# Elementwise work of a chunked delta rule, moved from VectorE to GpSimd and ScalarE

## The edit

All of it lies in the delta rule. The masks are no longer multiplied straight out of PSUM on VectorE: ScalarE copies the products out, and GpSimd multiplies the copies by three masks. The products with the masks in the decay stage, the scaled queries, the squares, the norm weight and the gate of the output stage, and the scaled keys of the state update go to GpSimd. In the levels the squarings wait for their own group and no longer for the last one, and every odd group adds `xkbw` by a product with the identity on TensorE, from where ScalarE copies it.

```diff
                                     start=True, stop=True)
                 mm_tok = ("pe2", p.cnt["pe2"])
 
-                @p.step("vector", waits=[mm_tok], inc="dv2")
+                @p.step("scalar", waits=[mm_tok], inc="ac2")
                 def _(e, h=h, bank=bank):
+                    return e.copy(out=Gl[:, h * 128:(h + 1) * 128], in_=bank[:, 0:128])
+
+                @p.step("scalar", inc="ac2")
+                def _(e, h=h, bank=bank):
+                    return e.copy(out=Qu[:, h * 128:(h + 1) * 128], in_=bank[:, 128:256])
+                gev_tok = ("ac2", p.cnt["ac2"])
+                pe_free[h % 2] = gev_tok
+
+                @p.step("gpsimd", waits=[gev_tok], inc="po2")
+                def _(e, h=h):
+                    return e.tensor_mul(out=Gu[:, h * 128:(h + 1) * 128],
+                                        in0=Gl[:, h * 128:(h + 1) * 128],
+                                        in1=maskUs[:, :])
+
+                @p.step("gpsimd", inc="po2")
+                def _(e, h=h):
+                    return e.tensor_mul(out=Qu[:, h * 128:(h + 1) * 128],
+                                        in0=Qu[:, h * 128:(h + 1) * 128],
+                                        in1=maskUi[:, :])
+
+                @p.step("gpsimd", inc="po2")
+                def _(e, h=h):
                     return e.tensor_mul(out=Gl[:, h * 128:(h + 1) * 128],
-                                        in0=bank[:, 0:128], in1=maskL[:, :])
-
-                @p.step("vector", inc="dv2")
-                def _(e, h=h, bank=bank):
-                    return e.tensor_mul(out=Gu[:, h * 128:(h + 1) * 128],
-                                        in0=bank[:, 0:128], in1=maskUs[:, :])
-
-                @p.step("vector", inc="dv2")
-                def _(e, h=h, bank=bank):
-                    return e.tensor_mul(out=Qu[:, h * 128:(h + 1) * 128],
-                                        in0=bank[:, 128:256], in1=maskUi[:, :])
-                pe_free[h % 2] = ("dv2", p.cnt["dv2"])
-            gmask_tok = ("dv2", p.cnt["dv2"])
+                                        in0=Gl[:, h * 128:(h + 1) * 128],
+                                        in1=maskL[:, :])
+            gmask_tok = ("po2", p.cnt["po2"])
 
             etypes = [(Aw, LU1, RU2, Gl), (ATw, LU2, RU1, Gu),
...
                     if comb is not None:
-                        @p.step("vector", waits=[ex_tok, gmask_tok], inc="dv2")
+                        @p.step("gpsimd", waits=[ex_tok, gmask_tok], inc="po2")
                         def _(e, wide=wide, comb=comb, gq=gq):
                             cb = comb[:, gq * 256:(gq + 1) * 256] \
                                 .rearrange("p (h o t) -> p h o t", o=1, t=128) \
...
             Tping = [ATw, ATw2]
-            sqA_tok = {0: None}
-            sqT_tok = {0: None}
+            sA_prev = [None] * 8
+            sT_prev = [None] * 8
...
                 for gq in range(8):
                     bA = next_bank() if lev < 6 else None
                     bT = next_bank()
-                    gsl = slice(gq * 512, (gq + 1) * 512)
-                    @p.step("tensor", waits=[sqA_tok.get(lev - 1), sqT_tok.get(lev - 1),
+                    @p.step("tensor", waits=[sA_prev[gq], sT_prev[gq],
                                              None if bA is None else bankf[id(bA)],
                                              bankf[id(bT)]] +
-                                            (ap_tok if lev == 1 else []),
+                                            ([ap_tok[gq]] if lev == 1 else []),
                             inc="pe2")
                     def _(e, gq=gq, lev=lev, bA=bA, bT=bT, half=half):
                         inst = None
...
                                           in_=bA[:, :])
                         sA_t.append(("ac2", p.cnt["ac2"]))
                         bankf[id(bA)] = sA_t[-1]
+                    else:
+                        sA_t.append(None)
                     @p.step("vector", waits=[t_sq], inc="dv2")
                     def _(e, gq=gq, bT=bT, half=half):
                         return e.tensor_copy(out=Tping[half][:, gq * 512:(gq + 1) * 512],
                                              in_=bT[:, :])
                     sT_t.append(("dv2", p.cnt["dv2"]))
                     bankf[id(bT)] = sT_t[-1]
-                sqA_tok[lev] = sA_t[-1] if sA_t else None
-                sqT_tok[lev] = sT_t[-1]
+                sA_prev = sA_t
+                sT_prev = sT_t
 
                 napt = []
                 for gq in range(8):
                     b = next_bank()
+                    use_ident = (gq % 2 == 1)
                     @p.step("tensor", waits=[sT_t[gq], ap_tok[gq], bankf[id(b)]],
                             inc="pe2")
-                    def _(e, gq=gq, b=b, half=half):
+                    def _(e, gq=gq, b=b, half=half, use_ident=use_ident):
                         inst = None
                         for i in range(4):
                             hp = gq * 4 + i
-                            inst = e.matmul(
-                                b[:, i * 128:(i + 1) * 128],
-                                Tping[half][:, hp * 128:(hp + 1) * 128],
-                                xkbw[:, gq * 512 + i * 128:gq * 512 + (i + 1) * 128],
-                                start=True, stop=True)
+                            sl = slice(i * 128, (i + 1) * 128)
+                            xs = xkbw[:, gq * 512 + i * 128:gq * 512 + (i + 1) * 128]
+                            if use_ident:
+                                e.matmul(b[:, sl], identb[:, :], xs,
+                                         start=True, stop=False)
+                                inst = e.matmul(b[:, sl],
+                                                Tping[half][:, hp * 128:(hp + 1) * 128],
+                                                xs, start=False, stop=True)
+                            else:
+                                inst = e.matmul(b[:, sl],
+                                                Tping[half][:, hp * 128:(hp + 1) * 128],
+                                                xs, start=True, stop=True)
                         return inst
                     t_ap = ("pe2", p.cnt["pe2"])
 
-                    @p.step("vector", waits=[t_ap], inc="dv2")
-                    def _(e, gq=gq, b=b):
-                        s = xkbw[:, gq * 512:(gq + 1) * 512]
-                        return e.tensor_add(out=s, in0=b[:, :], in1=s)
-                    bankf[id(b)] = ("dv2", p.cnt["dv2"])
+                    if use_ident:
+                        @p.step("scalar", waits=[t_ap], inc="ac2")
+                        def _(e, gq=gq, b=b):
+                            return e.copy(out=xkbw[:, gq * 512:(gq + 1) * 512],
+                                          in_=b[:, :])
+                        bankf[id(b)] = ("ac2", p.cnt["ac2"])
+                    else:
+                        @p.step("vector", waits=[t_ap], inc="dv2")
+                        def _(e, gq=gq, b=b):
+                            s = xkbw[:, gq * 512:(gq + 1) * 512]
+                            return e.tensor_add(out=s, in0=b[:, :], in1=s)
+                        bankf[id(b)] = ("dv2", p.cnt["dv2"])
                     napt.append(bankf[id(b)])
                 ap_tok = napt
...
                 qscL = Lqsc[gq % 2]
                 obfL = Lobf[gq % 2]
                 rofL, robL = Lrof[gq % 2], Lrob[gq % 2]
-                @p.step("vector", waits=[ew_tok, ew_ac, ld[("qf", ch)],
-                                         wv.get(("oq", gq % 2))], inc="dv2")
+                @p.step("gpsimd", waits=[ew_tok, ew_ac, ld[("qf", ch)],
+                                         wv.get(("oq", gq % 2))], inc="po2")
                 def _(e, gq=gq, par=par, qscL=qscL):
                     inst = None
                     for i in range(4):
                                             in0=qf[par][:, h * 128:(h + 1) * 128],
                                             in1=R3w[:, hp * 128:(hp + 1) * 128])
                     return inst
-                t_qsc = ("dv2", p.cnt["dv2"])
+                t_qsc = ("po2", p.cnt["po2"])
 
                 @p.step("tensor", waits=[t_qsc, ap_tok[gq], bankf[id(b)]], inc="pe2")
                 def _(e, gq=gq, b=b, qscL=qscL):
...
                     return e.copy(out=obfL[:, :], in_=b[:, :])
                 t_obf = ("ac2", p.cnt["ac2"])
 
-                @p.step("vector", waits=[t_obf], inc="dv2")
+                @p.step("gpsimd", waits=[t_obf], inc="po2")
                 def _(e, obfL=obfL, qscL=qscL):
                     return e.tensor_mul(out=qscL[:, :], in0=obfL[:, :], in1=obfL[:, :])
-                t_osq = ("dv2", p.cnt["dv2"])
+                t_osq = ("po2", p.cnt["po2"])
 
                 @p.step("tensor", waits=[t_osq], inc="pe2")
                 def _(e, b=b, qscL=qscL):
...
                 @p.step("vector", waits=[t_rrep, ld[("zf", ch)]], inc="dv2")
```

(23 more changed lines are left out.)

## The program it belongs to

```python
def step(S, inp):
    q_t, k_t, v_t, b_t, d_t = inp
    Sk = jnp.einsum('bhi,bhipj->bhpj', k_t, S)
    dv = b_t[..., None] * (v_t - Sk)
    upd = jnp.einsum('bhi,bhpj->bhipj', k_t, dv)
    S = S * d_t[:, :, None, :, None] + upd
    o = jnp.einsum('bhi,bhipj->bhpj', q_t, S)
    return (S, o)
S_final, outs = jax.lax.scan(step, S0, (qT, kT, vT, bT, dT))
...
rms = jax.lax.rsqrt(jnp.mean(out * out, axis=-1, keepdims=True) + EPS_RMS)
out = out * rms * norm_w
out = out.reshape(Bq, Tq, VD) * jax.nn.silu(z)
```

## The kernel as it stood

| what | value |
|---|---|
| median of 3 runs | 12014.31 us (11991.74 to 12199.77) |
| the profiled execution's own time | 12135.94 us |
| its span on the slowest core | 12134.4 us |
| busy: TensorE, VectorE, ScalarE, GpSimd | 49%, 43%, 18%, 4% of the span |
| chain that ended last: VectorE, TensorE, DMA, ScalarE | 33%, 30%, 17%, 10% |
| one chunk, from one state update to the next (4512.4 to 4833.5 us) | 321.1 us |

### One profiled run, no edit

One profiled execution on the slowest core, in us unless ns is written; L12 is line 12 of the kernel. 1 busy time (PEld: TensorE's weight loads), 2 busy tenths in 40 slices (PEclk: granted clock), 3 DMA queues, 4 the chain that ended last, 5 costly groups with the idle time before them and its releaser, 6 DMA issues.

```text
span 12134.4 us, 99797 instructions; the slowest of 8 cores (11966.3 to 12134.4 us)
## 1 busy us (share of the span) xinstructions
PE 5899.1 (49%) x30786; PEld 2881.9 (24%) x30786; DVE 5158.9 (43%) x9080; ACT 2134.1 (18%) x3597; POOL 480.8 (4%) x393
## 2 busy tenths in 40 slices
PE   5877655333333333333333333770565762676762
PEld 2333222122222222222222221320222320222320
DVE  2555677655555566555555553223010113110103
ACT  0111111222222222222222220000222220212120
POOL 0000111000000000000000000000000000000000
PEclk9999877655555555555555556995888985777765
DMA  4333222100000000000000003434434333434331
GB/s 84 84 83 84 68 57 57 32 17 18 18 18 18 18 17 8 17 17 19 19 18 19 18 15 84 75 70 114 51 47 53 41 45 75 51 35 49 35 45 54
DMA packets 917109, 529.54 MB, mean 44 GB/s; under 512 B 627694, under 2 KB 824430, under 8 KB 916590
## 3 DMA queue, kind: packets, MB, share of 16 engines
q0 software_dynamic: 366160, 201.61, 12.9%
q1 hardware_dynamic: 456990, 254.42, 7.9%
q10 hardware_dynamic: 93440, 67.12, 2.5%
HBM read 537.77 MB, written 117.44 MB: 54 GB/s over the span
## 4 chain that ended last, share of the span: by engine, by line
DVE 33%; PE 30%; DMA 17%; ACT 10%; issue 7%; DVEq 1%; ACTq 0%; SPq 0%; POOL 0%; POOLq 0%
PE p34u L1698 9%; PE p34d L1749 8%; DMA dnf<-downT 4%; DVE xkbw L1190 4%; PE pq L343 4%; PE p25y L1454 4%; DVE acc L411 3%; DVE ATw L1163 3%; DVE Etmp L1012 3%; DMA wf<-wqkvT 2%; ACT upb L1684 2%; DMA wf<-wzT 2%; DMA xr<-x1f_s 2%; DVE wbuf L328 1%; DMA zf<-zsil_s 1%
## 5 line engine op out<-in xcount | busy, mean ns | idle before, releaser
L343 PE MATMUL pq<-xTb,wbuf 128*128 128x512 bf16 x6144 | 1468.0, 404 | 728.2 <-DVE wbuf L328 528.5
L1759 DVE TENSOR_TENSOR y<-y,p34d 128x512 f32<-128x512 f32 x512 | 352.3, 688 | 2756.3 <-PE p34d L1749 2756.3
L1749 PE MATMUL p34d<-h1g,dnb 128*128 128x512 bf16 x4096 | 992.9, 411 | 657.7 <-ACT dnb L1725 657.7
L1698 PE MATMUL p34u<-x1b,upb 128*128 128x512 bf16 x4096 | 1064.6, 426 | 509.4 <-ACT upb L1684 509.4
L343 PEld LDWEIGHTS pq<-xTb,wbuf 128*128 128x128 bf16 x6144 | 624.8, 103 | 1570.9 <-issue 941.3
L1749 PEld LDWEIGHTS p34d<-h1g,dnb 128*128 128x128 bf16 x4096 | 424.3, 104 | 1226.2 <-issue 949.9
L1698 PEld LDWEIGHTS p34u<-x1b,upb 128*128 128x128 bf16 x4096 | 430.2, 107 | 1142.2 <-issue 853.1
L328 DVE CAST wbuf<-wf 128x2048 bf16<-128x2048 f32 x96 | 220.1, 2293 | 804.1 <-DMA wf<-wqkvT 557.4
L355 ACT COPY qrow<-pq 128x512 f32<-128x512 f32 x384 | 224.8, 585 | 1895.2 <-PE pq L343 1870.3
L1454 PE MATMUL p25y<-ogr,wo 128*128 128x512 bf16 x2048 | 482.3, 396 | 76.3 <-DMA wo<-woutT 76.3
L1708 ACT ACTIVATE h1g<-p34u,upsc 128x512 bf16<-128x512 f32 x256 | 175.9, 687 | 1858.5 <-PE p34u L1698 1858.5
(11 more groups left out here) (409 smaller groups left out, 9508.1 us busy)
## 6 DMA issues: line engine op xcount, KB each, us to landing
wf<-wqkvT SPq DMA_DIRECT2D x64, 1024.0 KB, 7.8
upf<-upT POOLq DMA_DIRECT2D x128, 512.0 KB, 7.6
dnf<-downT POOLq DMA_DIRECT2D x128, 512.0 KB, 5.1
qkvc_s<-obuf SPq DMA_DIRECT2D x64, 512.0 KB, 3.6
wf<-wzT SPq DMA_DIRECT2D x32, 1024.0 KB, 7.0
zsil_s<-obuf SPq DMA_DIRECT2D x32, 512.0 KB, 3.5
zf<-zsil_s ACTq DMA_DIRECT2D x16, 1024.0 KB, 12.0
og_s<-ogb SPq DMA_DIRECT2D x16, 1024.0 KB, 6.2
```

What stands on the lines that cost most here:

```text
L343: inst = e.matmul(pq[ts][:, :], wbuf[par][:, cc * 128:(cc + 1) * 128], xTb[:, cc * T + ts * 512: cc * T + (ts + 1) * 512], start=(cc == 0) ...
L1698: inst = e.matmul(bank[:, :], upb[:, cc * 128:(cc + 1) * 128], x1b[:, cc * TH + st2 * 512:cc * TH + (st2 + 1) * 512], start=(cc == 0), sto ...
L1749: inst = e.matmul(bank[:, :], dnb8[:, k8 * HID + cc * 128:k8 * HID + (cc + 1) * 128], h1g[:, k8 * TH + st2 * 512:k8 * TH + (st2 + 1) * 512 ...
L1759: return e.tensor_add(out=y2[:, cc * TH + st2 * 512:cc * TH + (st2 + 1) * 512], in0=y2[:, cc * TH + st2 * 512:cc * TH + (st2 + 1) * 512], ...
```

## Timing with the edit

The kernel now needs 2.4% less time.

| | before | after |
|---|---|---|
| median of 10 runs | 12081.83 us (11991.74 to 12199.77) | 11850.00 us (11747.11 to 12218.48) |
| profiled execution's own time | 12135.94 us | 11761.69 us |
| its span | 12134.4 us | 11760.1 us |
| busy: TensorE, VectorE, ScalarE, GpSimd | 49%, 43%, 18%, 4% | 48%, 36%, 21%, 19% |

The ratio of after to before is 0.9762, with a 95% interval of 0.972 to 0.9805: the kernel is 2.4% faster, and the interval just includes a gain of less than 2%. Medians and ratio differ a little because the ratio leaves out executions in which one half of the chip ran at a lower clock.

A forecast was written before the change was run, and what follows sets the result against it. The prediction took the length of serial loops through VectorE in 16 delta-rule chunks as the bound. Its terms, -17 - 7 + 30 - 7 = -1 us a chunk, set a little lower, gave 11960 us, range 11700 to 12250 us.

The forecast's parts named there:

- What bounds the chunk: Delta rule, 16 serial chunks of 321 us: the length of each serial loop through VectorE counts, not its 43% busy share.
- The levels: Levels of the delta rule, 74 us a chunk: a quarter of VectorE's groups moves, TensorE gets more matmuls; gain 7 us.
- Masks and decay: Masks and decay factors, 79 us a chunk: with the product on GpSimd, clamps and exponentials run ahead; gain about 17 us.
- The output stage: Output stage, 76.5 us a chunk: moved steps stay in the serial chain, 3.6 to 4 us a group; loses about 30 us.
- The state update: State update, 23.5 us a chunk: scaled keys prepared on GpSimd beside VectorE; gain about 7 us.
- The sum: All four stages of the delta rule together: -1 us a chunk, 16 us in 16 chunks, next to nothing.
- Within 2%: Whole kernel: time changes by no more than 2% either way; chance 0.6.
- faster by over 2%: Whole kernel: gains more than 2%; chance 0.25.
- The strongest way to the other side: Masks and scaled queries: at 0.6 us per 128-column GpSimd instruction, some 15 us a chunk more; kernel about 12250 us.

## Review

### Why the prediction had the signs right and the size too small

The main cause: the kernel is 2.4% faster (ratio 0.9762, interval 0.972 to 0.9805) because two stages of each of 16 chunks of the delta rule became about 20 us shorter each, while the output stage became 26 us longer (76.2 to 102.6 us). The levels fell from 78.0 to 57.6 us because a quarter of the evacuations (steps that bring a matmul's result out of PSUM) left VectorE, which sets their length; masks with decay factors fell from 80.9 to 60.7 us because the product left the loop of clamp, exponential and product. A chunk fell from 320.7 to 305.1 us, and 16 times 15.6 us are 250 us.

- **What bounds the chunk: right.** The prediction read each stage as a serial loop and not by the share of busy time. With only the levels part of the change a chunk took 300.4 us, with only the part on masks and decay 297.6 us, and with the whole change but its output part 274.5 us. Each stage moved by what changed in its own loop, apart from some 3 us in the preparation of the next chunk and 6 us in the state update in the last two of these runs.
- **The levels: the mis-sized term.** The prediction granted 7 us a chunk for the quarter of VectorE's groups that moves, because TensorE was to do 16 more matmuls a level "at a clock of 0.73". The measured gain is 20.4 us. VectorE's time from one evacuation to the next is 0.795 us; 16 in each of 6 levels are 76.3 us of the 78.0 before, and 12 are 57.2 of the 57.6 after. So the row of before (64 of 74 us busy on VectorE) already pointed to the answer, 6 x 4 x 0.795 = 19 us.
- **The step that failed there** was to take the granted clock of before as given, and TensorE with it as what limits the gain, where VectorE's evacuations set the length. A granted clock of 0.72 is a mean of stretches at the two levels, 1.2 and 2.4 GHz, and TensorE was waiting for VectorE in between. These are 128-column matmuls in the levels of before, first 0.11 us apart with a wait of 0.58 us for VectorE, a few us later 0.06 us apart (start us, us, engine, line):

```profile
4692.69 0.27 PE L1149 MATMUL py<-Aw,ATw 128*128 128x128 bf16 x1 [0.58 <-DVE xkbw L1190]
4692.85 0.31 PE L1149 MATMUL py<-Aw,ATw 128*128 128x128 bf16 x1
4692.96 0.31 PE L1150 MATMUL ps_a<-ATw,Aw 128*128 128x128 bf16 x1
...
4696.15 0.22 PE L1149 MATMUL ps_a<-Aw,ATw 128*128 128x128 bf16 x1
4696.21 0.22 PE L1150 MATMUL ps_b<-ATw,Aw 128*128 128x128 bf16 x1
```

At the slower pace the 640 matmuls of the change would need 640 x 0.107 = 68 us, about what the forecast gain of 7 us leaves; the prediction gives no working for its 7 us. But the clock went to 0.93 with the change (0.91 to 0.99 over 14 chunks). The extra work alone did not raise it so far: with the same extra products but all 16 evacuations on VectorE it was 0.68 to 0.81, and the levels took 75.8 us; without the extra products but with 12 evacuations on VectorE (a kernel that leaves out the sum of the odd groups) it was 0.92, and the levels took 57.2 us. The evacuations set the length, and the clock went with them. The Trainium skill's page "TensorE: Matmul & The Clock Gate" (Part 1: The HAM clock gate) says that the gate follows how busy the array has been of late; these runs agree as far as they go, since the clock was high where the levels took 57 us and TensorE was held up less (544 matmuls in 57.2 us, with the extra products left out, and not in 78.0). All three kernels with 12 evacuations also have the finer waits of the squarings; fewer evacuations with the old waits were not run, so how much of the 20 us needs both stays open.
- **Masks and decay: right, and partly by luck.** Forecast was a gain of 17 us, measured 20.2. With the product out of the loop, clamps and exponentials run ahead, and GpSimd sets the end with 48 products of 128 columns and 24 of 512. The forecast length of 60 us was met (60.7), but by two errors that cancel: the 48 masks followed each other every 0.57 us and not 0.5 (3 us more), the 24 products every 1.3 us and not 1.5 (5 us less), and 2 us pass before GpSimd starts. Masks and products were not moved one without the other. The gain came out larger because the stage was 80.9 us long before, cut at its events, and not 79, and because 79 - 60 is 19, where the prediction says 17 without a reason.
- **The output stage: right, a little over.** Forecast was a loss of 30 us, because the steps that move to GpSimd stay in the same chain; measured were 26.4. They take 5.3 us a group on GpSimd (5.8 forecast), and 1.8 us when they are put back on VectorE with all else changed (2.2 forecast). So put back, the stage fell to 76.5 us, a chunk to 274.5 us, and the kernel to 0.9305 of before (interval 0.9136 to 0.9474).
- **The state update: wrong.** Forecast was a gain of 7 us, measured 0.7. The scaled keys run beside VectorE as foreseen, but the scaling of 128 columns by a factor per row took 605 ns on GpSimd, not the 0.4 us of the estimate. GpSimd starts them when its last gate is done and takes 2.5 us from group to group, 8 groups 20.1 us of the stage's 22.2; the old loop on VectorE took 2.9 us a group and 22.9 in all. The 32 scalings at 0.2 us more are 6.6 us, the gain that is missing.
- **The sum.** Forecast were -17 - 7 + 30 - 7 = -1 us a chunk, measured -20.2 - 20.4 + 26.4 - 0.7, with small ones -15.5. The forecast of 11960 us lay 110 us above the median of 11850 us, which is inside the range given of 11700 to 12250 us; but the forecast change was 54 us from 12014 us and the measured one four to five times that. "Within 2%" was held likeliest (0.6), and "faster by over 2%" had 0.25. Of the errors, the levels alone make up 13 of the 14.5 us a chunk; the other three errors (3 and 4 to the good, 6 to the bad) nearly cancel, which is luck.
- **The strongest way to the other side**, a kernel of about 12250 us, needed 0.6 us for each 128-column instruction of GpSimd. It came true for the scaled keys (605 ns), but not for the masks and scaled queries (427 ns), on which its price rested.

### What to carry to other kernels

Size a stage by the engine that never waits in it: the count of its steps times their start-to-start time; the granted clock of a stage where TensorE waits for others was a result of that stage here, 0.72, and no limit for the next version, 0.93. Moving work to a slower engine pays where it leaves a loop (decay factors, 81 to 61 us) or the engine that sets the length (levels), and costs its full price where it stays in the same chain (output, 76 to 103 us). Judge each part of such a change alone: here the change without its output part takes a chunk from 320.7 to 274.5 us, three times the gain of the whole.

### What had not been expected of the hardware

**A one-input operation was dearer on GpSimd than a two-input one.** Per 128 columns in bf16, a scaling by an f32 factor per row took 605 ns and a product of two tiles 427; per 512 columns 1564 against 1040 to 1150. VectorE took 353 ns for the scaling of 512 columns and 426 for the product. The Trainium skill's "GPSIMD Engine Reference" (4.1 Engine selection) has it the other way, one input at roughly line rate and two inputs about twice as slow as VectorE; here the two-input product is 1150 / 426 = 2.7 times as slow and the scaling 1564 / 353 = 4.4 times, and the measurement decides. Whether the f32 factors are what makes the scaling dear was not tried.

**Loads landed sooner when one of them was issued elsewhere.** With only masks and decay changed, the queue of GpSimd reaches the load of the next chunk's queries after its products, in the middle of a chunk, and no longer at the chunk's start beside the other loads. The loads that the start waits for landed sooner. Before (KB each, median us from issue to landing):

```profile
zf<-zsil_s ACTq DMA_DIRECT2D x16, 1024.0 KB, 12.0
...
ktm<-qkvc_s SPq DMA_TRANSPOSE x16, 11.2
```

and with only masks and decay changed:

```profile
zf<-zsil_s ACTq DMA_DIRECT2D x16, 1024.0 KB, 8.2
...
ktm<-qkvc_s SPq DMA_TRANSPOSE x16, 8.5
```

The preparation of the next chunk, which waits for these keys (`ktm`), took 34.6 us in the chunk read and not the 38.4 of before; that is where the 3 us a chunk lie that this run gained beyond its own stages. With the whole change both loads of GpSimd fall at the chunk's start, the same two take 13.8 and 12.8 us, and the preparation 38.3. That the query load is what slowed the others was not tried by itself.
